# Halving the last two groups of a graph aggregation, and one aggregate instruction per tile for its layer norm

## The chip, the cores and the metric

The kernel runs on one NeuronCore of one Trainium2 chip. The core has five engines that run side by side, each in its own program order, and wait for each other only by semaphores: TensorE (PE; its weight loads have rows of their own, PEld), VectorE (DVE), ScalarE (ACT), GpSimd (POOL) and SyncE (SP), which here only issues DMAs. The metric is the time of one execution on the device in microseconds; before the change it is 741.53 us, the median of three runs (741.43 to 741.60).

## The reference

The inputs are `x` (8192 x 128), a dense adjacency matrix `adj` (8192 x 8192), a vector of gate logits and a 128 x 128 matrix, all float32. Cut to what matters:

```python
agg = jnp.matmul(jnp.matmul(adj, x), W_agg)
agg = jax.nn.relu(agg)
s = jax.nn.sigmoid(w)[:, None]
out = _layernorm(x + (s * agg + (1.0 - s) * x), axis=-1)

def _layernorm(x, axis=-1, eps=1e-05):
    m = jnp.mean(x, axis=axis, keepdims=True)
    v = jnp.var(x, axis=axis, keepdims=True)
    return (x - m) / jnp.sqrt(v + eps)
```

The first product is nearly all of the work: it reads 268 MB of `adj` once.

## The kernel before

**Blocks, groups, chunks.** The 8192 output rows are 16 blocks of 512. For each block, PE accumulates y^T (128 features x 512 rows) in one bank of PSUM, `y_acc[:, bank, :]`, over 64 chunks of 128 nodes. Four chunks are one group, of 1 MB of `adj`, and 16 groups are one block. Each group is one DMA of SP's into one of 8 slots of `adj_raw`. For accuracy every product is made three times from split values: ACT copies `adj_raw` to `adj_high` (rounded to fp32r, L200), DVE subtracts it to get `adj_low` (L315), and PE multiplies x_high by adj_high, x_high by adj_low and x_low by adj_high (L460), three matmuls of 512 columns per chunk, 12 per group. `adj_high` and `adj_low` have 4 ring places (`g % RING`), so ACT may split group g only when PE has done group g-4 (the semaphore `group_used`), and PE may multiply a group only when DVE has subtracted it (`low_ready`). `stream(s, ...)` is on each engine the loop over the 16 groups of block s.

**The order of the blocks.** Blocks 0 to 2 are woven group by group (`ORDER`), since each x chunk comes in then too. Their ends, four more steps each, are done later: those of blocks 0 and 1 in stream 3, those of blocks 2 and 3 in stream 4, and from stream 5 on each stream has one ending, that of the block before.

**The ending of a block** is a chain over all engines, and the tables `EARLY`, `LATE` and `ALONE` say ahead of which group g of the stream each step is put in its engine's program: ACT copies y^T to SBUF (`copy_y`, L229), PE multiplies it by the weights into `agg`, four tiles of 128 rows (`second_product`, L439), ACT applies relu and the gate (`gate_agg`, L242), DVE adds the residual (`mix`, L340), takes statistics per tile (`BN_STATS`, L349), and merges the even and odd halves of the statistics with five small instructions (L357 to L366), ACT takes the square root (`root`, L247), DVE makes 1/std with a Newton step (`invert`, L375 to L390, seven small instructions, five of them behind a semaphore of their own), ACT normalizes four tiles (L254) and stores them by a DMA (L261). POOL makes the residual of the next block as soon as `mix` has read the one before (L507).

```python
EARLY = Steps(copy=4, product=4, gate=8, mix=8, stats=8, root=10, invert=10, normalize=11, store=11)
LATE = Steps(copy=8, product=8, gate=12, mix=12, stats=12, root=14, invert=14, normalize=15, store=15)
```

**The last block** has nothing to hide its ending behind: after PE's last matmul ACT copies bank 3 in two halves, PE multiplies tile by tile, and the chain follows, with the normalization of two tiles on ACT and two on DVE (L429). SP then stores the whole block in one DMA (L190). Its `rows` are the first slot of `x_stage` by another name.

Of the kernel before, what the change touches and what calls it, by code (L numbers as in the profile page):

```python
# [8 lines left out]
ALU = mybir.AluOpType  # L9
ACT = mybir.ActivationFunctionType  # L10

P = 128
# [28 lines left out]

BANKS = WOVEN + 1

# [11 lines left out]
def build(nc, adj_groups, x_rows, gate_w, w_agg, out_rows):  # L55
    with ExitStack() as ctx:
# [28 lines left out]
        mean_sum = sbuf("mean_sum", [P, TILES])  # L85
        mean_gap = sbuf("mean_gap", [P, TILES])
        square_gap = sbuf("square_gap", [P, TILES])
        deviation = sbuf("deviation", [P, TILES])
        variance = sbuf("variance", [P, TILES])
# [6 lines left out]
        factor = sbuf("factor", [P, TILES])  # L96
# [30 lines left out]
        variance_ready = semaphore("variance_ready")  # L127
# [4 lines left out]
        last_normed_ready = semaphore("last_normed_ready")  # L132

        merge_step = semaphore("merge_step")
# [8 lines left out]
        def _(sp):  # L143
# [38 lines left out]
            for s in range(SLOTS - 1):  # L182
# [5 lines left out]
            sp.wait_ge(normed_ready, BLOCKS)  # L188
            sp.wait_ge(last_normed_ready, 1)
            sp.dma_start(out_rows[LAST], rows[LAST % 2].rearrange("p t d -> p (t d)"))\  # L190
              .then_inc(out_stored[LAST % 2], 16)

            for parity in (0, 1):
                sp.wait_ge(out_stored[parity], 16 * BLOCKS // 2)

        @block.scalar
        def _(act):
# [27 lines left out]
            def copy_y(b, bank, first=0, end=TILES, woven=False):  # L225


                act.wait_ge(group_used, WOVEN_GROUPS if woven else GROUPS * (b + 1))
                nc.scalar.activation(y_t[:, first:end, :].rearrange("d t p -> d (t p)"),  # L229
                                     y_acc[:, bank, first * P:end * P], ACT.Copy)\  # L230
                  .then_inc(y_copied, end - first)

            def gate_agg(b, parity, has_stored=True, tile_by_tile=False):
                if has_stored:

                    act.wait_ge(out_stored[parity], 8 * (b - parity))
                if not tile_by_tile:
                    act.wait_ge(agg_ready, TILES * (b + 1))
                for t in range(TILES):
                    if tile_by_tile:  # L240
                        act.wait_ge(agg_ready, TILES * b + t + 1)
                    nc.scalar.activation(rows[parity][:, t, :], agg[:, t, 0:D], ACT.Relu,  # L242
                                         scale=gate[:, b, t:t + 1]).then_inc(gated_ready, 1)

            def root(b):
                act.wait_ge(variance_ready, b + 1)
                nc.scalar.activation(std[:, :], variance[:, :], ACT.Sqrt, bias=eps[:, 0:1])\  # L247
                  .then_inc(std_ready, 1)


            def normalize(b, parity, tiles):
                act.wait_ge(rstd_ready, b + 1)
                for t in range(tiles):
                    last = nc.scalar.activation(rows[parity][:, t, :], rows[parity][:, t, :],  # L254
                                                ACT.Identity, scale=rstd[:, t:t + 1],
                                                bias=shift[:, t:t + 1])
                last.then_inc(normed_ready, 1)

# [5 lines left out]
            def stream(s, ending, last=False):  # L264
                for g in range(GROUPS):
                    for b, parity, bank, at, woven in ending:
# [6 lines left out]
                        if g == at.normalize:  # L273
                            normalize(b, parity, TILES)
# [22 lines left out]
            with act.Fori(3, BLOCKS // 2 - 1) as pair:  # L297
# [4 lines left out]

            copy_y(LAST, 3, 0, TILES // 2)
            copy_y(LAST, 3, TILES // 2, TILES)
            gate_agg(LAST, 1, tile_by_tile=True)
            root(LAST)
            normalize(LAST, 1, TILES // 2)

        @block.vector
        def _(dve):  # L310
# [22 lines left out]
            def mix(b, parity, tile_by_tile=False):  # L333
                dve.wait_ge(residual_ready, b + 1)
                if not tile_by_tile:
                    dve.wait_ge(gated_ready, TILES * (b + 1))
                for t in range(TILES):
                    if tile_by_tile:
                        dve.wait_ge(gated_ready, TILES * b + t + 1)
                    last = nc.vector.scalar_tensor_tensor(  # L340
                        rows[parity][:, t, :], residual[:, t, :], keep[:, b, t:t + 1],
                        rows[parity][:, t, :], ALU.mult, ALU.add)
                last.then_inc(mixed_ready, 1)


            def moments(b, parity):
                dve.wait_ge(mixed_ready, b + 1)
                for t in range(TILES):
                    last = nc.vector.bn_stats(stats[:, t, :], rows[parity][:, t, :])  # L349
                last.then_inc(stats_ready, 1)  # L350
                dve.wait_ge(stats_ready, b + 1)


                even_mean, even_dev = stats[:, :, 1], stats[:, :, 2]
                odd_mean, odd_dev = stats[:, :, 4], stats[:, :, 5]
                MERGE_STEPS = 2
# [179 lines left out]
```

## Time and profile before

| | |
|---|---|
| median of three runs | 741.53 us |
| the profiled execution | 741.32 us |
| its span, first to last instruction | 739.5 us |
| PE busy | 715.9 us (97% of the span), 3200 matmuls |
| DVE busy | 648.1 us (88%) |
| ACT busy | 552.6 us (75%) |
| DMA | 277 MB, mean 375 GB/s |
| granted TensorE clock, mean | 0.997 |

The profile is of one execution; its own time is 741.32 us, of which 1.8 us lie outside the span. Busy shares are averages over the whole span. What ended an engine's idle time stands in square brackets in a timeline: `[1.18 <-DVE adj_low L315]` is an engine that sat idle for 1.18 us until DVE's instruction of line 315 released it. A matmul's row lasts longer than the step from one matmul to the next, since matmuls are pipelined.

### The profile page before, as it was taken

The numbers are of one execution on the slowest core, as the hardware profiler recorded it, in microseconds if no ns is written. First come the engines' busy times: TensorE is split into PE (matmuls) and PEld (weight loads), VectorE is DVE, ScalarE is ACT, GpSimd is POOL, SyncE is SP. The second block draws the span as 40 slices with busy tenths as digits, with TensorE's granted clock in tenths as the row PEclk, the third lists the DMA queues.
The fourth block names the chain that finished last, engine by engine and source line by source line (L and its number), as shares of the span: only waits on it lengthen the run. The fifth ranks groups of instructions, "written<-read, shape, count | busy, mean of one in ns | idle before, by whom it ended". The sixth has DMA issues, their size and how long they took to land.

```text
span 739.5 us, 9862 instructions
## 1 busy us (share of the span) xinstructions
PE 715.9 (97%) x3200; PEld 591.1 (80%) x3200; DVE 648.1 (88%) x601; ACT 552.6 (75%) x440; POOL 42.7 (6%) x20
## 2 busy tenths in 40 slices
PE   4999999999998999999999999999999999999995
PEld 3778888787786888888888888888888888888884
DVE  5989999998888899898999989899898999889894
ACT  5877777786877777787776877777787776877772
POOL 0000000000000010100101010010100101010010
PEclk9999999999999999999999999999999999999998
DMA  9999999999998999999999999999999999999920
GB/s 355 417 419 419 419 418 417 423 421 421 407 389 316 402 376 397 377 384 414 352 404 362 390 404 367 410 357 388 376 375 421 361 393 352 396 405 350 418 110 14
DMA packets 42071, 277.24 MB, mean 375 GB/s; under 512 B 4800, under 2 KB 4928, under 8 KB 9536
## 3 DMA queue, kind: packets, MB, share of 16 engines
q1 hardware_dynamic: 39600, 272.91, 92.6%
q10 hardware_dynamic: 2448, 4.03, 1.4%
q8 instruction: 13, 0.21, 0.1%
q14 instruction: 10, 0.08, 0.0%
HBM read 272.73 MB, written 4.19 MB: 374 GB/s over the span
## 4 chain that ended last, share of the span: by engine, by line
PE 71%; DMA 14%; DVE 7%; ACT 4%; issue 2%; SPq 1%; ACTq 0%; DVEq 0%
PE y_acc L460 70%; DMA adj_raw<-adj_groups 14%; DVE adj_low L315 5%; ACT adj_high L200 3%; PE agg L439 1%; DVE stats L349 1%; ACT x_stage L254 1%; DVE x_stage L340 0%; ACT rows L254 0%; SPq L150 0%; DVE rows L340 0%; DVE mean_gap L357 0%; SPq L165 0%; ACTq L261 0%; DVE factor L384 0%
## 5 line engine op out<-in xcount | busy, mean ns | idle before, releaser
L315 DVE TENSOR_TENSOR adj_low<-adj_raw,adj_high 128x2048 fp32r<-128x2048 f32 (+1 forms) x261 | 580.6, 2252 | 71.0 <-ACT adj_high L200 69.6
L200 ACT ACTIVATE adj_high<-adj_raw 128x2048 fp32r<-128x2048 f32 (+1 forms) x261 | 488.4, 1884 | 139.9 <-PE y_acc L460 106.6
L460 PE MATMUL y_acc<-adj_high,x_high 128*128 128x512 f32 x1024 | 401.7, 392 | 15.3 <-DVE adj_low L315 15.2
L460 PE MATMUL y_acc<-adj_low,x_high 128*128 128x512 f32 x1024 | 399.2, 390 | 0.0
L460 PE MATMUL y_acc<-adj_high,x_low 128*128 128x512 f32 x1024 | 399.0, 390 | 0.0
L460 PEld LDWEIGHTS y_acc<-adj_high,x_high 128*128 128x128 f32 x1024 | 192.6, 188 | 59.1 <-issue 10.7
L460 PEld LDWEIGHTS y_acc<-adj_high,x_low 128*128 128x128 f32 x1024 | 192.6, 188 | 40.2
L460 PEld LDWEIGHTS y_acc<-adj_low,x_high 128*128 128x128 f32 x1024 | 192.7, 188 | 39.0
L507 POOL TENSOR_TENSOR residual<-x_high,x_low 128x512 f32<-128x512 f32 x16 | 42.5, 2657 | 666.0 <-DVE rows L340 300.9
L254 ACT ACTIVATE x_stage<-x_stage,shift,rstd 128x128 f32<-128x128 f32 x30 | 12.4, 484 | 16.4 <-DVE shift L390 16.4
L254 ACT ACTIVATE rows<-rows,shift,rstd 128x128 f32<-128x128 f32 x32 | 13.2, 484 | 12.8 <-DVE shift L390 12.8
L439 PEld LDWEIGHTS agg<-weights,y_t 128*128 128x128 f32 x128 | 16.7, 191 | 2.2 <-issue 1.0
L439 PE MATMUL agg<-weights,y_t 128*128 128x128 f32 x128 | 16.9, 275 | 0.6 <-ACT y_t L229 0.6
L329 DVE TENSOR_TENSOR x_low<-x_stage,x_high 128x512 fp32r<-128x512 f32 x16 | 11.0, 685 | 4.9 <-ACT x_high L222 4.9
L340 DVE SCALAR_TENSOR_TENSOR x_stage<-residual,keep,x_stage 128x128 f32<-128x128 f32 x32 | 9.1, 346 | 7.0 <-ACT x_stage L242 7.0
L229 ACT ACTIVATE y_t<-y_acc 128x512 f32<-128x512 f32 (+1 forms) x17 | 9.4, 559 | 7.3 <-PE y_acc L460 7.3
L222 ACT ACTIVATE x_high<-x_stage 128x512 fp32r<-128x512 f32 x16 | 9.8, 613 | 0.0
L242 ACT ACTIVATE x_stage<-agg,gate 128x128 f32<-128x128 f32 x32 | 9.0, 362 | 0.4 <-PE agg L439 0.4
L340 DVE SCALAR_TENSOR_TENSOR rows<-residual,keep,rows 128x128 f32<-128x128 f32 x32 | 9.1, 345 | 0.0
L242 ACT ACTIVATE rows<-agg,gate 128x128 f32<-128x128 f32 x32 | 9.0, 363 | 0.0
L247 ACT ACTIVATE std<-variance,eps 128x4 f32<-128x4 f32 x16 | 4.5, 283 | 3.7 <-DVE variance L366 3.7
L349 DVE BATCH_NORM_STATS2 stats<-x_stage 128x6 f32<-128x128 f32 x32 | 6.9, 280 | 0.1
(24 smaller groups left out, 46.7 us busy)
## 6 DMA issues: line engine op xcount, KB each, us to landing
adj_raw<-adj_groups SPq DMA_DIRECT2D x254, 1024.0 KB, 7.8
x_stage<-x_rows SPq DMA_DIRECT2D x16, 256.0 KB, 17.1
adj_raw<-adj_groups SPq DMA_DIRECT2D x4, 512.0 KB, 5.9
out_rows<-rows ACTq DMA_DIRECT2D x8, 256.0 KB, 6.4
out_rows<-x_stage ACTq DMA_DIRECT2D x7, 256.0 KB, 6.3
out_rows<-x_stage SPq DMA_DIRECT2D x1, 256.0 KB, 2.0
weights<-w_agg ACTq DMA_DIRECT2D x1, 64.0 KB, 5.0
gate_logits<-gate_w ACTq DMA_DIRECT2D x1, 32.0 KB, 3.1
```

Of the source, the lines that this page charges most:

```text
L200: nc.scalar.activation(adj_high[:, ring_slot, part], adj_raw[:, slot, part], ACT.Copy).then_inc(high_ready, end - first)
L222: nc.scalar.activation(x_high[:, part, :], x_stage[:, n % X_SLOTS, :, :], ACT.Copy)\
L229: nc.scalar.activation(y_t[:, first:end, :].rearrange("d t p -> d (t p)"), y_acc[:, bank, first * P:end * P], ACT.Copy)\
L242: nc.scalar.activation(rows[parity][:, t, :], agg[:, t, 0:D], ACT.Relu, scale=gate[:, b, t:t + 1]).then_inc(gated_ready, 1)
L254: last = nc.scalar.activation(rows[parity][:, t, :], rows[parity][:, t, :], ACT.Identity, scale=rstd[:, t:t + 1], bias=shift[:, t:t + 1])
L315: nc.vector.tensor_tensor(adj_low[:, g % RING, part], adj_raw[:, g % SLOTS, part], adj_high[:, g % RING, part].bitcast(F32), ALU.subtract)\
L329: nc.vector.tensor_tensor(x_low[:, part, :], x_stage[:, n % X_SLOTS, :, :], x_high[:, part, :].bitcast(F32), ALU.subtract)\
L340: last = nc.vector.scalar_tensor_tensor(rows[parity][:, t, :], residual[:, t, :], keep[:, b, t:t + 1], rows[parity][:, t, :], ALU.mult, AL ...
L349: last = nc.vector.bn_stats(stats[:, t, :], rows[parity][:, t, :])
L439: nc.tensor.matmul(agg[:, t, 0:D], y_t[:, t, :], weights[:, :], start=True, stop=True).then_inc(agg_ready, 1)
L460: last = nc.tensor.matmul(y_acc[:, bank, :], x_part[:, chunk, :], adj_part[:, g % RING, part], start=(chunk == 0 and n == 0), stop=(chunk ...
L507: nc.gpsimd.tensor_tensor(residual[:, :, :], x_high[:, tiles, :].bitcast(F32), x_low[:, tiles, :].bitcast(F32), ALU.add)\
```

## The change

Three things are changed, and the code of all three is in the diff, cut to its core.

First, one aggregate instruction per tile (`BN_AGGR`, giving mean and variance) stands in place of the five instructions that merged the statistics of four tiles, in every block; and the Newton step makes 1/std in one waited step fewer.

Second, PE multiplies groups 14 and 15 of the last block half by half: first the 256 columns of tiles 0 and 1, of both groups, into bank 1, then those of tiles 2 and 3 into bank 2. Groups 0 to 13 stay in bank 3, which ACT copies to `y_t` when group 13 is done; DVE adds each half of groups 14 and 15 to it.

Third, the whole ending of the last block runs per half: gate, mix, statistics, root, Newton step, normalization (one tile on ACT, one on DVE), and a DMA of 128 KB.

The hardware loops of ACT and DVE over streams 6 to 13 are written out, and PE's loop ends one pair earlier.

```diff
+            for half in (0, 1):
+                sp.wait_ge(half_normed_by_act, half + 1)
+                sp.wait_ge(half_normed_by_dve, half + 1)
+                part = slice(half * HALF_TILES, (half + 1) * HALF_TILES)
+                sp.dma_start(out_rows[LAST, :, half * HALF_TILES * D:(half + 1) * HALF_TILES * D],
+                             rows[LAST % 2][:, part, :].rearrange("p t d -> p (t d)"))\
+                  .then_inc(out_stored[LAST % 2], 16)
...
-            copy_y(LAST, 3, 0, TILES // 2)
-            copy_y(LAST, 3, TILES // 2, TILES)
-            gate_agg(LAST, 1, tile_by_tile=True)
-            root(LAST)
-            normalize(LAST, 1, TILES // 2)
...
+            copy_y(LAST, LAST_BANK, rest=HALVED_ROWS)
+            gate_half(LAST, last_parity, 0)
+            root_half(0)
+            gate_half(LAST, last_parity, 1)
+            normalize_half(last_parity, 0)
+            root_half(1)
+            normalize_half(last_parity, 1)
...
+            def sum_half(half):
+
+                dve.wait_ge(half_used, half + 1)
+                part = slice(half * HALF_TILES, (half + 1) * HALF_TILES)
+                both = y_t[:, part, :].rearrange("d t p -> d (t p)")
+                nc.vector.tensor_tensor(both, both, y_acc[:, HALF_BANKS[half], 0:HALF], ALU.add)                  .then_inc(half_summed, 1)
...
+            def take_moments(t):
+                return nc.vector.bn_aggr(moments[:, t, :], stats[:, t, :])
...
-                nc.vector.tensor_tensor(mean_gap[:, :], even_mean, odd_mean, ALU.subtract)
-                nc.vector.tensor_tensor(mean_sum[:, :], even_mean, odd_mean, ALU.add)
-                nc.vector.tensor_tensor(deviation[:, :], even_dev, odd_dev, ALU.add)\
-                  .then_inc(merge_step, 1)
...
+                for t in range(TILES):
+                    last = take_moments(t)
+                last.then_inc(moments_ready, 1)
...
+            dve.wait_ge(y_copied, TILES * BLOCKS)
+            sum_half(0)
+            mix_half(LAST, last_parity, 0)
+            find_half_moments(last_parity, 0)
+            invert_half(0)
+            sum_half(1)
+            mix_half(LAST, last_parity, 1)
+            find_half_moments(last_parity, 1)
+            normalize_half(last_parity, 0)
+            invert_half(1)
+            normalize_half(last_parity, 1)
...
+            def multiply_halves(s):
+                groups = range(GROUPS - HALVED_ROWS, GROUPS)
+                for half in (0, 1):
+                    for g in groups:
+                        for c in range(GROUP_CHUNKS):
+                            chunk = g * GROUP_CHUNKS + c
+                            if half == 0 and c % EDGE == 0:
+                                pe.wait_ge(low_ready, CHUNKS * s + chunk + EDGE)
+                            if half == 1 and chunk == CHUNKS - HALVED_ROWS * GROUP_CHUNKS + 3:
+
+                                pe.wait_ge(half_summed, 1)
+                                pe.wait_ge(gated_ready, TILES * s)
+                                second_product(0, HALF_TILES)
```

In DVE's program of stream 3, where two block endings lie close together, this stood around the second one's statistics:

```order
L340 SCALAR_TENSOR_TENSOR x_stage<-residual,keep,x_stage 128x128 x4
L349 BN_STATS stats<-x_stage 128x6 x4
L357 TENSOR_TENSOR mean_gap<-stats 128x4
L358 TENSOR_TENSOR mean_sum<-stats 128x4
L359 TENSOR_TENSOR deviation<-stats 128x4
L362 SCALAR_TENSOR_TENSOR square_gap<-mean_gap 128x4
L366 SCALAR_TENSOR_TENSOR variance<-deviation,square_gap 128x4
L315 TENSOR_TENSOR adj_low<-adj_raw,adj_high 128x2048 x2
```

and this stands there now (line numbers are those of the changed kernel):

```order
L378 SCALAR_TENSOR_TENSOR x_stage<-residual,keep,x_stage 128x128 x4
L397 BN_STATS stats<-x_stage 128x6 x4
L400 BN_AGGR moments<-stats 128x2 x4
L352 TENSOR_TENSOR adj_low<-adj_raw,adj_high 128x2048 x2
L426 TENSOR_SCALAR var_eps<-moments 128x4
L427 RECIPROCAL guess<-std 128x4
L429 TENSOR_TENSOR square<-guess 128x4
L432 SCALAR_TENSOR_TENSOR product<-square,var_eps 128x4
L436 SCALAR_TENSOR_TENSOR rstd<-product,guess 128x4
L440 SCALAR_TENSOR_TENSOR shift<-moments,rstd 128x4
```

Four aggregates, each with one input, have taken the place of five instructions with two inputs each (the fourth reads `mean_gap` twice); the subtractions of the next groups stand right behind them, as before.

At the end of DVE's program, behind the last subtraction of the last block, the changed kernel has:

```order
L375 TENSOR_TENSOR y_t<-y_t,y_acc 128x256 [waits half_used,y_copied]
L378 SCALAR_TENSOR_TENSOR x_stage<-residual,keep,x_stage 128x128 [waits gated_ready,residual_ready]
L378 SCALAR_TENSOR_TENSOR x_stage<-residual,keep,x_stage 128x128 [waits gated_ready]
L397 BN_STATS stats<-x_stage 128x6 [waits half_mixed] x2
L400 BN_AGGR moments<-stats 128x2 [waits half_stats_ready] x2
L426 TENSOR_SCALAR var_eps<-moments 128x2 [waits half_std_ready]
L427 RECIPROCAL guess<-std 128x2
L429 TENSOR_TENSOR square<-guess 128x2 [waits half_invert_step]
L432 SCALAR_TENSOR_TENSOR product<-square,var_eps 128x2 [waits half_invert_step]
L436 SCALAR_TENSOR_TENSOR rstd<-product,guess 128x2 [waits half_invert_step]
L440 SCALAR_TENSOR_TENSOR shift<-moments,rstd 128x2 [waits half_invert_step]
L375 TENSOR_TENSOR y_t<-y_t,y_acc 128x256 [waits half_used]
```

The sum of the second half (the last row) stands behind the whole Newton step of the first half.

On PE, the second half of the last two groups begins with nine matmuls of 256 columns, of which the last six stand here, and then the weights product of the first two tiles:

```order
L557 MATMUL y_acc<-adj_high,x_high 128x256
L557 MATMUL y_acc<-adj_low,x_high 128x256
L557 MATMUL y_acc<-adj_high,x_low 128x256
L557 MATMUL y_acc<-adj_high,x_high 128x256
L557 MATMUL y_acc<-adj_low,x_high 128x256
L557 MATMUL y_acc<-adj_high,x_low 128x256
L507 MATMUL agg<-weights,y_t 128x128 x2
L557 MATMUL y_acc<-adj_high,x_high 128x256
```

Before, these two groups were 24 matmuls of 512 columns and the four of the weights product came behind all of them; now there are 48 of 256 columns, with two of the four put among them after the 33rd.

## Rows read from the trace of the kernel before

**Rows 1.** The page, busy time, share of the span and count, first line.

```profile
PE 715.9 (97%) x3200; PEld 591.1 (80%) x3200; DVE 648.1 (88%) x601; ACT 552.6 (75%) x440; POOL 42.7 (6%) x20
```

**Rows 2.** Waits over the whole span: total us, times, longest.

```profile
PE y_acc L460 <- DVE adj_low L315: 15.2, 8, 8.6
```

**Rows 3.** Timeline of PE: start us, duration, what; streams 3 and 4.

```profile
178.44 0.39 PE L460 MATMUL y_acc<-adj_high,x_low 128*128 128x512 f32 x1
180.01 0.50 PE L460 MATMUL y_acc<-adj_high,x_high 128*128 128x512 f32 x1 [1.18 <-DVE adj_low L315]
...
189.86 0.50 PE L460 MATMUL y_acc<-adj_high,x_high 128*128 128x512 f32 x1 [1.28 <-DVE adj_low L315]
```

**Rows 4.** Timeline of DVE in stream 3, end of block 1.

```profile
172.46 2.29 DVE L315 TENSOR_TENSOR adj_low<-adj_raw,adj_high 128x2048 fp32r<-128x2048 f32 x1 [2.01 <-ACT adj_high L200]
...
175.84 0.87 DVE L349 BATCH_NORM_STATS2 stats<-x_stage 128x6 f32<-128x128 f32 x4
176.75 0.46 DVE L357 TENSOR_TENSOR mean_gap<-stats 128x4 f32<-128x4 f32 x1
...
177.66 4.49 DVE L315 TENSOR_TENSOR adj_low<-adj_raw,adj_high 128x2048 fp32r<-128x2048 f32 x2
182.07 0.16 DVE L375 TENSOR_SCALAR var_eps<-variance 128x4 f32<-128x4 f32 x1
182.14 0.17 DVE L376 RECIPROCAL guess<-std 128x4 f32<-128x4 f32 x1
...
183.22 2.29 DVE L315 TENSOR_TENSOR adj_low<-adj_raw,adj_high 128x2048 fp32r<-128x2048 f32 x1
```

**Rows 5.** Timeline of ACT in stream 3: both normalizations.

```profile
168.28 1.65 ACT L254 ACTIVATE rows<-rows,shift,rstd 128x128 f32<-128x128 f32 x4 [1.21 <-DVE shift L390]
...
183.34 1.65 ACT L254 ACTIVATE x_stage<-x_stage,shift,rstd 128x128 f32<-128x128 f32 x4 [3.46 <-DVE shift L390]
```

**Rows 6.** Timeline of POOL in stream 3.

```profile
175.88 1.30 POOL L507 TENSOR_TENSOR residual<-x_high,x_low 128x512 f32<-128x512 f32 x1 [13.77 <-DVE x_stage L340]
```

**Rows 7.** The chain that ended last, in order of time: PE in stream 15.

```profile
696.52 0.89 PE agg L439 x8
697.41 32.67 PE y_acc L460 x144
```

**Rows 8.** Timeline of the weight loads of the same weights product.

```profile
696.13 1.08 PEld L439 LDWEIGHTS agg<-weights,y_t 128*128 128x128 f32 x8
```

**Rows 9.** Timeline of the last 10 us, all engines; some rows of each.

```profile
730.16 0.66 ACT L229 ACTIVATE y_t<-y_acc 128x256 f32<-128x256 f32 x2 [7.30 <-PE y_acc L460]
...
730.69 1.13 PE L439 MATMUL agg<-weights,y_t 128*128 128x128 f32 x8 [0.63 <-ACT y_t L229]
...
731.73 1.14 DVE L340 SCALAR_TENSOR_TENSOR x_stage<-residual,keep,x_stage 128x128 f32<-128x128 f32 x4 [6.97 <-ACT x_stage L242]
...
732.90 0.87 DVE L349 BATCH_NORM_STATS2 stats<-x_stage 128x6 f32<-128x128 f32 x4
...
734.35 0.16 DVE L366 SCALAR_TENSOR_TENSOR variance<-deviation,square_gap 128x4 f32<-128x4 f32 x1
...
734.88 0.17 DVE L375 TENSOR_SCALAR var_eps<-variance 128x4 f32<-128x4 f32 x1 [0.36 <-ACT std L247]
...
735.96 0.16 DVE L390 SCALAR_TENSOR_TENSOR shift<-mean_sum,rstd 128x4 f32<-128x4 f32 x1
...
736.15 0.88 ACT L254 ACTIVATE x_stage<-x_stage,shift,rstd 128x128 f32<-128x128 f32 x2 [1.31 <-DVE shift L390]
...
737.05 0.35 SPq L190 DMA_DIRECT2D out_rows<-x_stage  x1
```

**Rows 10.** One group by line: count, busy us, mean ns of one, idle before.

```profile
L329 DVE TENSOR_TENSOR x_low<-x_stage,x_high 128x512 fp32r<-128x512 f32 x16 | 11.0, 685 | 4.9 <-ACT x_high L222 4.9
```

**Rows 11.** DMA issues from 732 us on: KB each, median us to landing; and GB/s in 40 slices of that stretch.

```profile
GB/s 0 0 0 0 0 0 0 0 0 0 0 0 0 0 0 0 0 0 0 0 0 0 0 0 0 0 0 0 0 0 0 366 377 366 270 0 0 0 0 0
...
out_rows<-x_stage SPq DMA_DIRECT2D x1, 256.0 KB, 2.0
```

More of the change, by code:

```diff
@@ L223, in split_x_high, with copy_y @@
                   .then_inc(x_high_ready, GROUP_CHUNKS)
[L225 to L233, printed above, removed]
+            def copy_y(b, bank, woven=False, rest=0):
+                act.wait_ge(group_used, WOVEN_GROUPS if woven else GROUPS * (b + 1) - rest)
+                nc.scalar.activation(y_t.rearrange("d t p -> d (t p)"), y_acc[:, bank, :], ACT.Copy)\
+                  .then_inc(y_copied, TILES)
@@ L239, in gate_agg, with gate_half @@
                 for t in range(TILES):
[L240 to L243, printed above, removed]
+                    gate_tile(b, parity, t)
+            def gate_half(b, parity, half):
+                for t in range(half * HALF_TILES, (half + 1) * HALF_TILES):
+                    act.wait_ge(agg_ready, TILES * b + t + 1)
+                    gate_tile(b, parity, t)
@@ L252, in normalize, with normalize_tile @@
+            def normalize_tile(parity, t):
+                return nc.scalar.activation(rows[parity][:, t, :], rows[parity][:, t, :],
+                                            ACT.Identity, scale=rstd[:, t:t + 1],
+                                            bias=shift[:, t:t + 1])
+            def normalize(b, parity):
                 act.wait_ge(rstd_ready, b + 1)
[L253 to L256, printed above, removed]
+                for t in range(TILES):
+                    last = normalize_tile(parity, t)
@@ L296, in _ @@
             stream(5, [(4, 0, 0, ALONE, False)])
-            with act.Fori(3, BLOCKS // 2 - 1) as pair:
+            for pair in range(3, BLOCKS // 2 - 1):
                 stream(2 * pair, [(2 * pair - 1, 1, 3, ALONE, False)])
@@ L334, in mix @@
+            def mix(b, parity):
                 dve.wait_ge(residual_ready, b + 1)
-                if not tile_by_tile:
-                    dve.wait_ge(gated_ready, TILES * (b + 1))
+                dve.wait_ge(gated_ready, TILES * (b + 1))
                 for t in range(TILES):
[L338 to L342, printed above, removed]
@@ L394, in stream, with normalize_half @@
+            def normalize_half(parity, half):
+                dve.wait_ge(half_rstd_ready, half + 1)
+                for t in range(half * HALF_TILES + 1, (half + 1) * HALF_TILES):
+                    last = nc.vector.tensor_scalar(rows[parity][:, t, :], rows[parity][:, t, :],
+                                                   rstd[:, t:t + 1], shift[:, t:t + 1],
+                                                   ALU.mult, ALU.add)
+                last.then_inc(half_normed_by_dve, 1)
             def stream(s, ending, last=False):
@@ L416, in _ @@
             stream(5, [(4, 0, ALONE)])
-            with dve.Fori(3, BLOCKS // 2 - 1) as pair:
+            for pair in range(3, BLOCKS // 2 - 1):
                 stream(2 * pair, [(2 * pair - 1, 1, ALONE)])
@@ L421, in _ @@
             stream(LAST, [(LAST - 1, 0, ALONE)], last=True)
[L423 to L432 removed]
+            last_parity = LAST % 2
+            dve.wait_ge(y_copied, TILES * BLOCKS)
[9 more added lines that the diff above has]
+            normalize_half(last_parity, 1)
         @block.tensor
```

183 lines of the change are left out of this document (109 added, 74 removed).

## The prediction

> **What bounds the kernel now.** I read the page first: PE is busy for 97% of the span [rows 1], so the kernel is a stream of matmuls, and a change gains only where PE waits, or behind PE's last matmul. The waits come next: PE waited for DVE's subtraction 8 times, 15.2 us in all, 8.6 of it before the first matmul [rows 2]. Asked stretch by stretch, the rest is 1.3 us up to 60 us, 0.4 around 135 us, and four waits in streams 3 and 4, two in each, at 180.01 and 189.86 us [rows 3] and 48.5 us later once more. The timelines of DVE and ACT there show why. Two block endings lie in each of these streams, and from 157 to 190 us the work goes in one chain between DVE and ACT: merge and subtractions, the Newton step, ACT's normalization that waits for `shift` (1.21 and 3.46 us) [rows 5], then ACT's next split, for which DVE waits 2.0 us [rows 4]. From 238 us on no wait of PE's is left: 192 matmuls take 43.5 us stream after stream. What happens on DVE there costs nothing, since ACT waits for PE before each split. So two places count: the chain in streams 3 and 4, and the last 10 us, where nothing is hidden [rows 9].
>
> **The merge in streams 3 and 4.** In the second ending the five merging instructions take from 176.75 us to the next subtraction at 177.66 us, 0.91 us [rows 4]. The first of them took 0.46 us, and it ends at 177.21, just when POOL's residual ends (175.88 + 1.30 = 177.18) [rows 4, 6]; in the last block, where POOL is idle, all five take 0.74 us with the gap ahead of them (732.90 + 0.87 to 734.35 + 0.16) [rows 9]. The statistics, with one input, ran beside POOL at no cost: 0.87 us for four in both places [rows 4, 9]. So I take it that an instruction with two inputs from SBUF waits for POOL's, and one with one input does not.
>
> The Trainium skill ("SBUF — State Buffer", section "SBUF: two separate sides") says as much: a DVE instruction with two SBUF inputs is kept out while a GpSimd instruction that reads SBUF holds the ports. By that rule the aggregate would run beside POOL and the merge shrink as in my sum; were any DVE instruction blocked, the gain would be that of the first rival.
>
> No row shows an aggregate. From below it costs the step between two tiny unwaited instructions, 0.07 to 0.08 us (182.07 to 182.14) [rows 4]; from above that of the statistics of 128 elements, (0.87 - 0.28)/3 = 0.20 us. I take 0.08, since an aggregate reads six numbers per partition, as near to the tiny ones as can be. Four then end their issue at 176.75 + 0.32 = 177.07, and the next subtraction, which has two inputs, waits for POOL until 177.20: 0.46 us earlier. At a step of 0.16 the gain is 0.27, at 0.20 it is 0.11, and beyond 0.23 a loss, which nothing excludes.
>
> **The Newton step.** Seven instructions take 1.15 us (182.07 to 183.22) [rows 4], five of them behind a wait, about 0.20 us each. One waited step goes: 0.20 us.
>
> **Does it reach PE?** Each ending gives 0.46 + 0.20 = 0.66 us, and both lie on the chain: the first ends in `shift`, for which ACT waits [rows 5], and its gain arrives at the subtraction at 172.46 through ACT's split (DVE waits for it for 2.01 us) [rows 4]. Behind the second merge, group 12 comes 0.66 + 0.46 = 1.12 us earlier. PE without its wait would start it at 178.44 + 0.23 = 178.67, and started at 180.01 [rows 3]: 0.22 us of 1.34 stays. Group 15 comes 1.32 us earlier, 189.86 becoming 188.54; PE would reach it at 178.89 + 3 x 2.72 = 187.05, so it still waits and nothing is swallowed. Stream 4 repeats it. Front: 2 x 1.32 = **2.64 us**. The other cover, DMA, does not bind: ACT's waits there are for PE and `shift`, none for a landing. The longer programs of DVE, ACT and PE add no work; the first 238 us run from written-out code already.
>
> **The halved groups.** 512 columns take 32.67/144 = 0.227 us a step [rows 7]. The nearest row to 256 columns is the weights product: four float32 products of 128 columns appear as eight records, each with its weight load, in 0.89 us, 0.111 us a step [rows 7]. A load lasts about 0.19 us, but eight take 1.08, so they start every (1.08 - 0.19)/7 = 0.127 us or less, overlapped [rows 8]. Half of 0.227 is 0.113. Bounds: 0.111 and 0.127; I take 0.116. PE begins the last two groups at 730.08 - 0.39 - 23 x 0.227 = 724.47 us (before's clock). Half 0 is summed by 724.47 + 23 x 0.116 + 0.28 + 0.09 + 0.43 = 727.9, where 0.43 is the sum of 256 columns, between 0.345 for 128 (a mix) and 0.685 for 512 [rows 10]. PE asks for it after 33 halved matmuls, at 728.30: no wait. ACT's copy of bank 3 is done by 725.4, under the halved matmuls. The second half ends on PE at about 730.8, 0.45 us of it the weights product.
>
> **The last ending.** Before, from PE's weights product at 730.69 to `shift` at 735.96 there are 5.27 us [rows 9]. Per half, two mixes go (each (1.14 - 0.345)/3 = 0.265), two statistics (0.39), the merge of 0.74 becomes two aggregates (0.03 + 0.08 + 0.16), and one Newton step goes: 5.27 - 0.53 - 0.39 - 0.47 - 0.20 = 3.68 us. Half 0: 728.30 + 3.68 = 731.98 for `shift`. DVE takes its program in order, and the sum of half 1 is queued behind that Newton step, with PE, which is done at 730.8, waiting for it: the sum runs 732.06 to 732.49. Then 0.12 to PE, 3.68 to `shift`, 0.19 to ACT, 0.48 for one tile in place of two (0.88) and 0.02 to SP: 736.98, against 737.05 before [rows 9]. So the long halving gains 0.07 us at the issue. The last DMA moves 128 KB in place of 256 KB, and the bytes of 256 KB took four slices of 0.19 us [rows 11]: half of 0.70 is 0.35. The rest of its 2.0 us does not shrink. Tail: **0.4 us**; 0.6 at a step of 0.111, 0.05 at 0.127.
>
> **Sum.** 2.64 + 0.4 = 3.05 us off the profiled execution's 741.32 gives 738.3; the median lies 0.21 above that execution, so I predict **738.5 us**. Its own range, from both ends of the halved matmul's step and of the sum of 256 columns, with an aggregate at up to 0.12 a step, is 738.0 to 739.3. A measurement of this kernel can tell about 0.2% (1.5 us) from no change.
>
> **Rivals.**
> - *The aggregate waits for POOL as well, or costs 0.16 to 0.20 a step.* For it: no row has one. Against it: the statistics, of the same kind, ran beside POOL. Blocked, four would end at 177.18 + 0.34 = 177.52 and gain 0.14 + 0.20 per ending, 1.36 in all: 741.53 - 1.36 - 0.4 = 739.8. At 0.20 a step: 4 x 0.31 + 0.2 = 1.4, 740.1. Chance 0.18.
> - *Weight loads do not overlap the halved matmuls.* Each pair then takes at least the load's 0.19 us; 33 x 0.072 = 2.4 us later for half 0 and all behind it: 740.9, no difference that can be told. Against it: eight loads in 1.08 us [rows 8]. Chance 0.07. The Trainium skill ("TensorE: Matmul & The Clock Gate", section "Part 3: Packing small matmuls — row/col tiling") has the rule that a weight load overlaps a matmul in flight only when it uses other rows of the array, which speaks for this rival; the rows, all with 128 rows, disagree with it.
> - *Slower: narrow matmuls run at the rate of plain float32.* The weights product takes 0.89/4 = 0.222 us for 128 columns, 1.74 ns a column, four times that of the 512-column ones [rows 7]. If 256 columns fell to that rate, a step would be 0.445 and PE done at 724.47 + 48 x 0.445 + 0.45 + 0.37 = 746.65; the last DMA would be issued at 751.6, and the time 753. It decides from a step of about 0.24: from 0.20 on PE's own end sets the second sum, and 33 x 0.124 + 15 x 0.04 = 4.7 us eats the 3.05 and 1.6 more. Against it: both are fed as the same kind as now, only half as wide. Chance 0.03.
> - *Slower: an aggregate of over 0.33 us a step.* Each of the four endings then loses 4 x 0.33 + 0.03 - 0.91 - 0.20 = 0.24 us in place of gaining 0.66, and the tail, with four on its path, 4 x 0.25 - 0.4 = 0.6: 743.1, the point from which it decides. Chance 0.04.
> - *The front's gain is swallowed by a cover I have not seen* (a landing, a ring place): only the tail stays, 741.1. Chance 0.06.
>
> **How the numbers follow.** The forecast has 0.62. The range has to leave out at most 2 in 10: from 737.8, below the forecast's own range, to 740.6, which takes in the first rival and leaves out the others (0.20). Faster by over 0.2% is below 740.05: the forecast, most of the first rival (0.15) and little else, 0.78. Within 0.2%: the rest of it, the loads, the swallowed gain, 0.15. Slower: 0.07.
>
> **What would show it.** In stream 3 four aggregates between statistics and subtraction in about 0.35 us, overlapping POOL's residual, and the subtraction starting where POOL ends; PE's wait at group 12 near 0.2 us in place of 1.3, that at group 15 about as long as now but 1.3 us earlier, so that PE leaves stream 3 1.3 us and stream 4 2.6 us earlier. In the last block matmuls of 256 columns every 0.11 to 0.12 us, no wait at the 34th, PE idle from 730.8 (less 2.64) until the second sum, that sum right behind the first half's `shift`, and the last DMA landing in 1.6 to 1.7 us. Wrong would be: PE's waits gone from streams 3 and 4 but new ones elsewhere, a step of 0.19 or more, or aggregates that start only where POOL ends.

## The result and the profile after

The changed kernel takes 737.40 us, the median of five runs (737.29 to 737.65), against 741.50 us for the kernel before: a ratio of 0.9945 with an interval of 0.9934 to 0.9957, or 4.1 us less. The prediction was 738.5 us, with a range of 737.8 to 740.6: the direction was right, and the time lies 0.4 us below the range. The profiled execution is of 737.37 us with a span of 735.6 us, so it is compared with the 741.32 us and 739.5 us of before.

The waits over the span first (total us, times, longest), which answer to [rows 2]:

```profile
PE y_acc L528 <- DVE adj_low L352: 11.9, 6, 8.5
```

Two of PE's eight waits are gone, the first of each pair in streams 3 and 4. They were 1.18 and 1.16 us, so only 2.3 of the 3.3 us by which the total fell are theirs. Most of the rest is the wait at 14 us, 1.04 us before and 0.19 now; it ended at nearly the same time in both (14.26 and 14.17 us) and is anything from 0.16 to 1.36 us where the other profiles show it, so it is not an effect of the change. The timeline of PE in stream 3 (start us, duration, what, and in brackets the idle time ahead) says which ones; it answers to [rows 3]:

```profile
178.61 0.39 PE L528 MATMUL y_acc<-adj_high,x_low 128*128 128x512 f32 x1
178.87 0.50 PE L528 MATMUL y_acc<-adj_high,x_high 128*128 128x512 f32 x1
...
186.96 0.39 PE L528 MATMUL y_acc<-adj_high,x_low 128*128 128x512 f32 x1
188.53 0.50 PE L528 MATMUL y_acc<-adj_high,x_high 128*128 128x512 f32 x1 [1.19 <-DVE adj_low L352]
```

Group 12 follows group 11 with 0.03 us lost, where before it came 1.34 us late; group 15 still waits, but starts at 188.53 where it started at 189.86. The same group in stream 4, first in the kernel before, then in the changed one:

```profile
238.34 0.50 PE L460 MATMUL y_acc<-adj_high,x_high 128*128 128x512 f32 x1 [1.28 <-DVE adj_low L315]
```

```profile
235.36 0.50 PE L528 MATMUL y_acc<-adj_high,x_high 128*128 128x512 f32 x1 [1.17 <-DVE adj_low L352]
```

So PE leaves the two streams 2.98 us earlier. The DVE timeline of both endings in stream 3 answers to [rows 4]:

```profile
161.84 0.38 DVE L400 BATCH_NORM_AGGREGATE moments<-stats 128x2 f32<-128x6 f32 x4
162.14 4.49 DVE L352 TENSOR_TENSOR adj_low<-adj_raw,adj_high 128x2048 fp32r<-128x2048 f32 x2
166.55 0.16 DVE L426 TENSOR_SCALAR var_eps<-moments 128x4 f32<-128x4 f32 x1
...
167.49 2.29 DVE L352 TENSOR_TENSOR adj_low<-adj_raw,adj_high 128x2048 fp32r<-128x2048 f32 x1
171.80 2.29 DVE L352 TENSOR_TENSOR adj_low<-adj_raw,adj_high 128x2048 fp32r<-128x2048 f32 x1 [2.01 <-ACT adj_high L216]
...
176.08 0.38 DVE L400 BATCH_NORM_AGGREGATE moments<-stats 128x2 f32<-128x6 f32 x4
176.52 4.50 DVE L352 TENSOR_TENSOR adj_low<-adj_raw,adj_high 128x2048 fp32r<-128x2048 f32 x2
```

and POOL's beside them, to [rows 6]:

```profile
160.98 1.30 POOL L599 TENSOR_TENSOR residual<-x_high,x_low 128x512 f32<-128x512 f32 x1 [27.15 <-DVE rows L378]
175.22 1.30 POOL L599 TENSOR_TENSOR residual<-x_high,x_low 128x512 f32<-128x512 f32 x1 [12.94 <-DVE x_stage L378]
```

ACT's two normalizations, to [rows 5]:

```profile
167.61 1.66 ACT L277 ACTIVATE rows<-rows,shift,rstd 128x128 f32<-128x128 f32 x4 [0.38 <-DVE shift L440]
...
182.01 1.66 ACT L277 ACTIVATE x_stage<-x_stage,shift,rstd 128x128 f32<-128x128 f32 x4 [3.41 <-DVE shift L440]
```

Four aggregates take 0.30 us to the next subtraction in the first ending, and the Newton step 0.94 us. In the second ending the subtraction started only at 176.52, the end of POOL's row. In the first it started at 162.14, although POOL's row runs to 162.28. That is 0.07 us after the start of the last aggregate (161.84 + 0.38 - 0.15), the step between two tiny instructions that wait for nothing, so nothing of a wait can be seen there. Both endings of stream 4 look like the first of stream 3.

The last ending of DVE, which answers to [rows 9]:

```profile
724.61 0.42 DVE L375 TENSOR_TENSOR y_t<-y_t,y_acc 128x256 f32<-128x256 f32 x1 [3.60 <-PE y_acc L557]
726.33 0.62 DVE L378 SCALAR_TENSOR_TENSOR x_stage<-residual,keep,x_stage 128x128 f32<-128x128 f32 x2 [1.29 <-ACT x_stage L249]
726.86 0.48 DVE L397 BATCH_NORM_STATS2 stats<-x_stage 128x6 f32<-128x128 f32 x2
727.25 0.30 DVE L400 BATCH_NORM_AGGREGATE moments<-stats 128x2 f32<-128x6 f32 x2
...
728.77 0.16 DVE L440 SCALAR_TENSOR_TENSOR shift<-moments,rstd 128x2 f32<-128x2 f32 x1
728.85 0.41 DVE L375 TENSOR_TENSOR y_t<-y_t,y_acc 128x256 f32<-128x256 f32 x1
730.24 0.61 DVE L378 SCALAR_TENSOR_TENSOR x_stage<-residual,keep,x_stage 128x128 f32<-128x128 f32 x2 [0.98 <-ACT x_stage L249]
730.77 0.48 DVE L397 BATCH_NORM_STATS2 stats<-x_stage 128x6 f32<-128x128 f32 x2
731.17 0.30 DVE L400 BATCH_NORM_AGGREGATE moments<-stats 128x2 f32<-128x6 f32 x2
...
732.69 0.16 DVE L440 SCALAR_TENSOR_TENSOR shift<-moments,rstd 128x2 f32<-128x2 f32 x1
```

PE's side of it, in the last matmuls of 256 columns and the two weights products (the four records of each make two tiles):

```profile
725.18 0.28 PE L557 MATMUL y_acc<-adj_low,x_high 128*128 128x256 f32 x1
725.30 0.28 PE L557 MATMUL y_acc<-adj_high,x_low 128*128 128x256 f32 x1
725.42 0.61 PE L507 MATMUL agg<-weights,y_t 128*128 128x128 f32 x4
...
727.54 0.28 PE L557 MATMUL y_acc<-adj_high,x_low 128*128 128x256 f32 x1
729.32 0.71 PE L507 MATMUL agg<-weights,y_t 128*128 128x128 f32 x4 [1.50 <-DVE y_t L375]
```

The weight loads (PEld) of the two halved matmuls at 725.18 and 725.30 start at 725.06 and 725.18, and last longer than the step:

```profile
725.06 0.19 PEld L557 LDWEIGHTS y_acc<-adj_low,x_high 128*128 128x128 f32 x1
725.18 0.19 PEld L557 LDWEIGHTS y_acc<-adj_high,x_low 128*128 128x128 f32 x1
```

A halved matmul takes 0.12 us a step, and PE asks for the first weights product without a wait. Then PE is done with its second half at 727.82, and waits 1.50 us for a sum that DVE starts at 728.85, right behind `shift`. The statistics of each half start before the second mix is over (726.86 against 726.33 + 0.62 = 726.95), and the first aggregate before the second statistics are (727.25 against 727.34): the waits per tile let them overlap. The DMAs (KB each, median us to landing), to [rows 11]:

```profile
out_rows<-x_stage SPq DMA_DIRECT2D x2, 128.0 KB, 1.7
```

The sum of the whole, on the profiled executions: PE starts the last two groups at 721.47 in place of 724.47, 3.0 us earlier; from there the last DMA is issued after 11.9 us (at 733.4) in place of 12.6, and it lands 0.3 us sooner. 3.0 + 0.65 + 0.3 = 3.95 us, the difference of the two times. Written-out loops gave nothing: from the weights product in stream 5 to the last two groups it is 472.4 us in both kernels.

### The profile page after: what moved, and what is told of

Read it like the earlier page. It is cut to its first block, busy times and chain, and to the rows that moved or that the text cites. A ratio compares the mean times of both kernels' runs of the same rounds, so it can differ in the third digit from the quotient of the medians.

```text
span 735.6 us, 9375 instructions
## 1 busy us (share of the span) xinstructions
PE 716.6 (97%) x3224; PEld 593.2 (81%) x3224; DVE 639.1 (87%) x577; ACT 554.1 (75%) x440; POOL 42.7 (6%) x20
## 4 chain that ended last, share of the span: by engine, by line
PE 69%; DMA 16%; DVE 8%; ACT 4%; issue 2%; SPq 1%; ACTq 0%; DVEq 0%
PE y_acc L528 67%; DMA adj_raw<-adj_groups 16%; DVE adj_low L352 6%; ACT adj_high L216 3%; PE agg L507 1%; DVE stats L397 1%; PE y_acc L557 1%; ACT x_stage L277 1%; DVE x_stage L378 0%; ACT rows L277 0%; SPq L163 0%; DVE rows L378 0%; DVE moments L400 0%; ACTq L293 0%; SPq L178 0%
## 5 line engine op out<-in xcount | busy, mean ns | idle before, releaser
L528 PE MATMUL y_acc<-adj_high,x_high 128*128 128x512 f32 x1016 | 398.6, 392 | 12.0 <-DVE adj_low L352 11.9
L277 ACT ACTIVATE x_stage<-x_stage,shift,rstd 128x128 f32<-128x128 f32 x30 | 12.6, 484 | 11.8 <-DVE shift L440 11.8
L245 ACT ACTIVATE y_t<-y_acc 128x512 f32<-128x512 f32 x16 | 9.3, 582 | 2.6 <-PE y_acc L528 2.6
L397 DVE BATCH_NORM_STATS2 stats<-rows 128x6 f32<-128x128 f32 x32 | 6.9, 279 | 0.1
```

Of the source, the lines that this page charges most:

```text
L245: nc.scalar.activation(y_t.rearrange("d t p -> d (t p)"), y_acc[:, bank, :], ACT.Copy)\
L277: return nc.scalar.activation(rows[parity][:, t, :], rows[parity][:, t, :], ACT.Identity, scale=rstd[:, t:t + 1], bias=shift[:, t:t + 1])
L397: return nc.vector.bn_stats(stats[:, t, :], rows[parity][:, t, :])
L528: last = nc.tensor.matmul(y_acc[:, bank, :], x_part[:, chunk, :], adj_part[:, g % RING, part], start=(chunk == 0 and n == 0), stop=(chunk ...
```

## The experiments

The kernel before ran again beside the experiments, with a median of 741.49 us beside experiments 1 to 4 and of 741.66 us beside 5 to 8; the ratios are to these runs. The changed kernel did not run again, so a difference to its 737.40 us is uncertain by some 0.2 us in experiments 5 to 7.

**1. The aggregates and the shorter Newton step alone.** On the kernel before:

```diff
-                even_mean, even_dev = stats[:, :, 1], stats[:, :, 2]
...
-                nc.vector.scalar_tensor_tensor(variance[:, :], deviation[:, :], 1.0 / D,
-                                               square_gap[:, :], ALU.mult, ALU.add)\
+                for t in range(TILES):
+                    last = nc.vector.bn_aggr(moments[:, t, :], stats[:, t, :])
+                last.then_inc(variance_ready, 1)
...
```

> The kernel before with only the aggregates and the shorter Newton step; the ending of the last block is as before, over four tiles and one copied bank (DVE's loop is written out, ACT's and PE's stay loops). Theory A: streams 3 and 4 give 3.0 to 3.2 us by four shorter endings, and the last ending another 0.5 (its merge of 0.74 becomes about 0.38, and one Newton step of 0.20 goes): 737.8 to 738.2 us, and what halving adds is only the last 0.4 to 0.6 us. Rival: the front's gain comes from elsewhere (written-out loops, a luckier start): 740 us or more, with the merge in streams 3 and 4 shorter and PE's waits as before.

Measured: 737.95 us (737.71 to 738.27), ratio 0.9954 (0.9941 to 0.9968), as theory A has it. Its last ending on DVE:

```profile
730.06 0.87 DVE L349 BATCH_NORM_STATS2 stats<-x_stage 128x6 f32<-128x128 f32 x4
730.97 0.38 DVE L355 BATCH_NORM_AGGREGATE moments<-stats 128x2 f32<-128x6 f32 x4
731.71 0.17 DVE L361 TENSOR_SCALAR var_eps<-moments 128x4 f32<-128x4 f32 x1 [0.36 <-ACT std L247]
```

From the statistics' start to `var_eps` are 1.65 us, against 1.98 in [rows 9]: the merge gave 0.33, the Newton step 0.20. So 3.55 of the 4.1 us need no halving at all, and the halves add 0.55. Little of that is the halved chain itself: from the start of the last two groups (721.62 us here) the last DMA is issued after 12.06 us, against 11.93 in the changed kernel, and its 256 KB land in 2.0 us against 1.7 for 128 KB. The remaining 0.15 us is where the last two groups start, 721.47 in the changed kernel.

**2. The halves alone.** On the changed kernel, the five merging instructions and the seven of the Newton step put back in blocks 0 to 14:

```diff
-                for t in range(TILES):
-                    last = take_moments(t)
-                last.then_inc(moments_ready, 1)
+                nc.vector.tensor_tensor(mean_gap[:, :], even_mean, odd_mean, ALU.subtract)
+                nc.vector.tensor_tensor(mean_sum[:, :], even_mean, odd_mean, ALU.add)
...
```

> The changed kernel with the five merging instructions and the long Newton step put back in blocks 0 to 14; the last block keeps its halves, aggregates and short Newton step. Theory A: PE's waits at groups 12 and 15 of streams 3 and 4 come back, 3.0 to 3.2 us: 740.3 to 740.7 us, so 0.8 to 1.2 us of the change are the last block's. Rival (the halves bring the larger part): below 740.0.

Measured: 740.59 us (740.15 to 740.88), ratio 0.9988 (0.9979 to 0.9998), within theory A's numbers. The old merge stands again in stream 3 and takes 0.92 us to the next subtraction:

```profile
177.12 0.45 DVE L418 TENSOR_TENSOR mean_gap<-stats 128x4 f32<-128x4 f32 x1
...
178.04 4.49 DVE L359 TENSOR_TENSOR adj_low<-adj_raw,adj_high 128x2048 fp32r<-128x2048 f32 x2
```

So the last block's part of the change is 0.9 us, and streams 3 and 4 give 3.2. Experiment 1 has it as 0.53 + 0.55 = 1.1 and 3.0: the two ways of splitting the change agree within 0.2 us.

**3. Barriers in the last block.** This takes away only the overlap of tiles within a half:

```diff
-                for t in tiles:
-                    dve.wait_ge(half_mixed, t + 1)
-                    take_stats(parity, t).then_inc(half_stats_ready, 1)
-                for t in tiles:
-                    dve.wait_ge(half_stats_ready, t + 1)
-                    last = take_moments(t)
+                dve.wait_ge(half_mixed, (half + 1) * HALF_TILES)
+                for t in tiles:
+                    take_stats(parity, t).then_inc(half_stats_ready, 1)
+                dve.wait_ge(half_stats_ready, (half + 1) * HALF_TILES)
+                for t in tiles:
+                    last = take_moments(t)
```

> The changed kernel, but in the last block DVE takes the statistics of a half only when both of its tiles are mixed, and the aggregates only when both statistics are done, as the whole block did before. Theory A (the step of the prediction that failed: waits per tile let DVE's instructions overlap, each barrier costing 0.11 to 0.12 us, two per half, and both halves lie on the path): 737.4 + 0.45 = 737.8 to 737.9 us, and 0.23 us from the first mix to the first aggregate in each half in the profile. Rival (the waits per tile gain nothing, the shorter last ending comes from shorter semaphore latencies): 737.4 to 737.5.

Measured: 737.96 us (737.61 to 738.51), ratio to the kernel before 0.9955 (0.9941 to 0.9968), 0.56 us above the changed kernel where 0.45 was expected; its five runs spread over 0.9 us, so the rows say more than the time. The DVE rows of its first half:

```profile
726.54 0.61 DVE L378 SCALAR_TENSOR_TENSOR x_stage<-residual,keep,x_stage 128x128 f32<-128x128 f32 x2 [1.29 <-ACT x_stage L249]
727.19 0.49 DVE L397 BATCH_NORM_STATS2 stats<-x_stage 128x6 f32<-128x128 f32 x2
727.71 0.25 DVE L400 BATCH_NORM_AGGREGATE moments<-stats 128x2 f32<-128x6 f32 x2
...
729.17 0.16 DVE L440 SCALAR_TENSOR_TENSOR shift<-moments,rstd 128x2 f32<-128x2 f32 x1
```

From the first mix to the first aggregate are 1.17 us in place of 0.92, as expected, but to `shift` 2.63 in place of 2.44: 0.06 of the 0.25 comes back between the first aggregate and `var_eps`, where the two aggregates no longer wait one by one. Two halves make 0.38 us. The rest of the 0.56 is not of this edit: the first mix itself came 0.21 us later in this profile, and PE was already 0.19 us later at its wait near 136 us (136.32 against 136.13). The rival (nothing from overlap) is out.

**4. The kernel before with a short POOL instruction.** Does POOL's residual hold up the merge?

```diff
+                cols = slice(0, 32 if 1 <= b <= 4 else D)
-                nc.gpsimd.tensor_tensor(residual[:, :, :], x_high[:, tiles, :].bitcast(F32),
+                nc.gpsimd.tensor_tensor(residual[:, :, cols], x_high[:, tiles, cols].bitcast(F32),
...
```

> The kernel before, but POOL adds only the first 32 of 128 columns of the residual for blocks 1 to 4, so that it is done before DVE's merge begins; the other columns of these blocks keep an old residual. Theory A (the first two-input instruction of the merge waited for POOL's, 0.30 us each time): mean_gap takes 0.17 in place of 0.46 us in streams 3 and 4, and 4 x 0.30 = 1.2 us come back at the end: 740.3 us. Rival (mean_gap is slow for a reason of its own, as its wait for the statistics): 741.5, no difference.

Measured: 740.40 us (740.06 to 741.05), ratio 0.9985 (0.9976 to 0.9994): 1.1 us less than before, 1.2 expected. The profiled execution is the slowest of the eleven (741.05 us), so durations are read from it and no start times. DVE and then POOL in its stream 3:

```profile
177.37 0.17 DVE L357 TENSOR_TENSOR mean_gap<-stats 128x4 f32<-128x4 f32 x1
...
178.00 4.49 DVE L315 TENSOR_TENSOR adj_low<-adj_raw,adj_high 128x2048 fp32r<-128x2048 f32 x2
```

```profile
176.50 0.45 POOL L508 TENSOR_TENSOR residual<-x_high,x_low 128x128 f32<-128x128 f32 x1 [14.30 <-DVE x_stage L340]
```

`mean_gap` takes 0.17 in place of the 0.46 us of [rows 4], and the merge 0.63 in place of 0.91. The wait for POOL is shown, and with it some 1.1 of the 3.2 us that the aggregates and the Newton step gave in streams 3 and 4.

**5. The second sum ahead of the first Newton step.** The profile after shows a sum queued behind work it does not need.

```diff
-            invert_half(0)
             sum_half(1)
+            invert_half(0)
             mix_half(LAST, last_parity, 1)
```

> The changed kernel with the sum of the second half moved ahead of the first half's Newton step in DVE's program. Theory A (the second sum is queued behind a step it does not need; PE's second half is done 1.0 us before that sum starts): the sum runs from 727.9 instead of 728.85 us, and all behind it comes 0.8 to 0.9 us earlier: 736.5 to 736.7 us. Rival (the first half's Newton step, now 0.4 us later, holds up the mix of the second half): 737.2 or more.

Measured: 736.25 us (736.14 to 736.43), ratio 0.9924 (0.9911 to 0.9938), 1.15 us below the changed kernel where 0.8 to 0.9 was expected. On DVE:

```profile
727.83 0.42 DVE L375 TENSOR_TENSOR y_t<-y_t,y_acc 128x256 f32<-128x256 f32 x1 [0.31 <-PE y_acc L557]
...
729.02 0.16 DVE L440 SCALAR_TENSOR_TENSOR shift<-moments,rstd 128x2 f32<-128x2 f32 x1
729.23 0.61 DVE L378 SCALAR_TENSOR_TENSOR x_stage<-residual,keep,x_stage 128x128 f32<-128x128 f32 x2
```

The sum starts 1.02 us earlier, as soon as PE is done, and the first half's Newton step fills the time in which PE and ACT work; the second mix comes 1.01 us earlier (729.23 against 730.24). The two profiled executions, 736.36 and 737.37 us, are 1.01 us apart too, so the queue cost 1.0 us by the rows; the other 0.1 of the 1.15 is within what the two sets of runs differ by. The rival is out: the second mix follows ACT's gate by 0.40 us (728.83 to 729.23) as in the changed kernel (729.84 to 730.24), so the later Newton step does not hold it up.

**6. Other places in the tables, on the changed kernel.** What is left of PE's waits in streams 3 and 4?

```diff
-EARLY = Steps(copy=4, product=4, gate=8, mix=8, stats=8, root=10, invert=10, normalize=11, store=11)
-LATE = Steps(copy=8, product=8, gate=12, mix=12, stats=12, root=14, invert=14, normalize=15, store=15)
+EARLY = Steps(copy=4, product=4, gate=8, mix=8, stats=8, root=10, invert=10, normalize=12, store=12)
+LATE = Steps(copy=8, product=8, gate=12, mix=12, stats=12, root=13, invert=13, normalize=15, store=15)
```

> The changed kernel with other places in the tables of streams 3 and 4: EARLY normalize and store at 12 in place of 11, LATE root and invert at 13 in place of 14. Theory A (what is left of PE's waits there, 1.33 us per stream at group 15, is DVE standing idle for 2.0 us because ACT's next split is queued behind a normalization that waits for shift): both idle stretches of 2.0 us go, and PE's waits with them, 2.5 to 3.0 us: 734.4 to 734.9 us. Rival (DVE has too much work in these streams, so the wait moves to group 13 or 14): 735.5 to 737.

Measured: 734.14 us (733.93 to 734.29), ratio to the kernel before 0.9895 (0.988 to 0.991), 3.3 us below the changed kernel and 0.3 below what was expected. PE's waits over the span:

```profile
PE y_acc L528 <- DVE adj_low L352: 10.5, 4, 8.4
```

None of them lies in streams 3 and 4 any more: the last is at 136 us. The waits were a matter of order, not of DVE's work. In the first ending ACT now makes one split more ahead of the normalization that waits for `shift`:

```profile
165.34 3.92 ACT L216 ACTIVATE adj_high<-adj_raw 128x2048 fp32r<-128x2048 f32 x2
169.16 1.64 ACT L277 ACTIVATE rows<-rows,shift,rstd 128x128 f32<-128x128 f32 x4
```

In the second it is the other way about: root and Newton step come one group earlier, so that `shift` is there when ACT comes to the normalization. DVE no longer stands idle for 2.0 us. The two delays at group 15 made 2.7 us; from the first weights product of stream 3 to that of stream 5 PE takes 3.2 us less, as a matmul behind a wait is followed only after 0.34 us (188.53 to 188.87) in place of 0.227, and such slower starts go too.

**7. Both.** Experiments 5 and 6 in one kernel, with the two diffs above.

> Both of the two edits: the second sum ahead of the first Newton step, and the other places in the tables. Theory A: they lie in different places and add up, 733.6 to 734.1 us. Rival: one of them hides the other, no lower than the better of the two alone.

Measured: 733.13 us (732.74 to 733.50), ratio 0.9882 (0.9866 to 0.9897). That is 0.5 us below the expected numbers, as experiments 5 and 6 were below theirs. The two add up to within 0.2 us (1.15 + 3.26 = 4.41, measured 4.27), and on the profiled executions exactly (1.01 + 3.15 = 4.16, measured 4.18). DVE in its stream 3, where both stretches of 2.0 us are gone:

```profile
167.47 4.49 DVE L352 TENSOR_TENSOR adj_low<-adj_raw,adj_high 128x2048 fp32r<-128x2048 f32 x2
172.45 1.14 DVE L378 SCALAR_TENSOR_TENSOR x_stage<-residual,keep,x_stage 128x128 f32<-128x128 f32 x4 [0.48 <-ACT x_stage L249]
...
182.92 8.90 DVE L352 TENSOR_TENSOR adj_low<-adj_raw,adj_high 128x2048 fp32r<-128x2048 f32 x4 [0.30 <-ACT adj_high L216]
```

This version beats both kernels, by 8.5 us the one before and by 4.3 us the changed one.

**8. Other places in the tables, on the kernel before.** The diff of experiment 6 alone.

> The kernel before with only the other places in the tables. Theory A: without the two stretches of 2.0 us on DVE, PE's four waits in streams 3 and 4 (1.3 to 1.4 us each) go even with the five merging instructions, 5 to 6 us: 735.6 to 736.5 us; then the front of the change, 3.1 us, would be worth nothing on top of it, since the merge then lies under PE's matmuls. Rival (the merge is on the path whatever the order): 738 to 739.

Measured: 735.36 us (735.10 to 735.72), ratio 0.9912 (0.9897 to 0.9927), 6.3 us below the kernel before where 5 to 6 were expected. Its waits of PE:

```profile
PE y_acc L460 <- DVE adj_low L315: 9.7, 3, 8.9
```

With the five merging instructions still in place PE no longer waits in streams 3 and 4. Against experiment 6 the whole change is then worth 735.36 - 734.14 = 1.2 us, about what the last block gives (0.9 to 1.1): the 3.2 us of the front are hidden as soon as the order covers them.

## Why the prediction was wrong

- **Where PE waits, and why: right.** Only streams 3 and 4 and the last ending moved. Experiments 1 and 2 put the larger part in front, as forecast, though both parts are larger than the forecast's 2.64 and 0.4 us: 3.0 to 3.2 and 0.9 to 1.1.
- **The aggregate: right.** It was taken at 0.08 us a step; four and the gap take 0.30 us. With one input it ran beside POOL, as the statistics do. The rule of the Trainium skill ("SBUF — State Buffer", section "SBUF: two separate sides"), by which a two-input instruction of DVE is kept out while POOL reads, is borne out by experiment 4: 0.29 us less of `mean_gap`. That section has the ports held for the whole instruction, and there the rows differ a little: in the kernel before `mean_gap` went on 0.14 us ahead of the end of POOL's row. The measurement decides.
- **The merge's gain: mis-sized.** The term was 0.46 us per ending, because the next subtraction was to wait for the end of POOL's row: the prediction took the end of `mean_gap`'s row (177.21, beside 177.18) for the moment of its release, though the 0.17 us that the instruction takes by itself come after its release. In three of the four endings it started 0.14 us ahead of that end, 1.16 us after POOL's start, and the gain was 0.62; only at 176.52 did it start at that end. `mean_gap` shows the moment of before: held up by 0.29 of its 0.46 us, it went on at about 177.04, 1.16 us after POOL's start. The four endings give 3 x 0.82 + 0.68 = 3.14 us against 2.64; 0.16 of it does not show in the profile, where the chain of stream 3 began that much later (the first subtraction at 157.56 against 157.40), and PE's last wait of stream 4 ended 2.98 us earlier. That stream 3 alone gave 1.33 us where the prediction had 1.32 is luck: 1.49 of gain, less this 0.16.
- **It reaches PE: right.** Group 12 lost its wait but for 0.03 us, group 15 kept one and came 1.33 us earlier in stream 3.
- **The halved groups: right.** 0.12 us a step, between the ends 0.111 and 0.127, nearer the upper: 0.12 us lost over 33 of them. The weight loads of 0.19 us start every 0.12 us beside running matmuls, so both rivals on the matmuls are out. The rule that the Trainium skill gives ("TensorE: Matmul & The Clock Gate", section "Part 3: Packing small matmuls — row/col tiling"), by which a load overlaps a matmul in flight only on other rows of the array, would have asked for at least those 0.19 us a step here, by my estimate; the measurement decides against it.
- **The last ending: this step failed.** The term "5.27 - 0.53 - 0.39 - 0.47 - 0.20 = 3.68 us", used twice, took the time of two tiles off a chain whose barriers (all mixes before any statistics, all statistics before any merge) it kept. The changed code waits tile by tile. Measured: 725.42 to 728.77 and 729.32 to 732.69, 3.35 and 3.37 us. Experiment 3 puts the barriers back and finds 0.19 us per half, which shows that part of the cause; the other 0.12 is the shorter way from PE over ACT to the first mix (729.32 to 730.24, 0.92 us, where 730.69 to 731.73 was 1.04 in [rows 9]). Why that way is shorter with two tiles no experiment tried. 0.33 + 0.31 us, less 0.06 net of small terms (0.12 lost by the halved matmuls, 0.08 won at the second sum, 0.02 lost behind `shift`), is the 0.58 by which the issue of the last DMA came earlier than forecast.
- **The queue behind the Newton step: right.** The second sum stood where the prediction had put it (728.85, which is 731.85 by the clock of before, against 732.06), 1.0 us after PE was done, where the prediction's numbers make it 1.3. Experiment 5 shows that it cost 1.0 us, which the forecast had counted in.

The two sizes together, 0.36 in front and 0.58 at the end, are the 0.9 us by which the profiled execution's 737.37 lies below the sum's 738.3. Another 0.2 of the miss is the step from that execution to the median, taken as 0.21 from the kernel before and 0.03 here. The range was too narrow below, since neither term was given an end on that side: I had bounded what the new instructions cost, and not what the old chain would lose when its barriers went.

What stays open is why one subtraction of four started at the end of POOL's row and three did not, at the same distance from its start within 0.01 us. It is no accident of one execution: in all six profiled kernels with aggregates in these streams it is the second ending of stream 3 that starts 1.30 to 1.31 us after POOL, and the other three start at 1.15 to 1.17. Whether POOL is the cause there was not tried. Nor can the three tell when POOL lets go, since an instruction that waits for nothing would have started at the same moment.

## What to carry to other kernels

When a chain is re-cut into smaller pieces, go through its waits and not only through its instructions: a wait for all pieces that becomes a wait for one piece gives back the tail of an instruction each time, here 0.19 us for two such waits, net. When an engine that is waited for is itself idle in the same stretch, look first at what is queued ahead of its releaser: here four numbers in a table gave 6.3 us on the kernel before, more than the cheaper instructions, and hid what those had gained.

## What the runs showed of the hardware

- The first merging instruction of DVE, with two inputs, met POOL's residual, a row of 1.30 us, and went on about 1.16 us after POOL's start; with a residual of 0.45 us it took 0.17 in place of 0.46 us. Of the four subtractions behind the aggregates three started 1.16 us after POOL's start without a wait that shows, and the fourth after 1.30 us. Statistics and aggregates, with one input, were not held up at all.
- A wait of DVE for both tiles in place of one costs the overlap with the instruction ahead: 1.17 in place of 0.92 us from the first mix to the first aggregate, with two such waits.
- Four aggregates of six numbers per partition take 0.38 us, and 0.30 us to the next instruction, about 0.07 us each, as the step between two tiny ones that do not wait (182.07 to 182.14 in [rows 4]).
- A matmul of 256 fp32r columns with a weight load of its own takes 0.12 us a step, where one of 512 takes 0.227.
